# Guidance of both images in one pass over two column tiles, and gathers written out without an index copy

## The diff under test

In `guidance` the weights are padded to 64 columns, and the two images' matmuls of a tap stand next to each other, one writing partitions 0 to 63 of the same accumulator, the other 64 to 127. One copy, three turns, and one set of softmax and split operations then serve both images; the three bf16 parts lie interleaved in one tile. The two buffer sets now alternate over the chunks, the loop is written out, and a chunk's turning back is ordered after the next chunk's turning. In layer 3 the six chunks of a job are written out, and the gathers read their indices from the job's own index tile. The removed lines of the four engine bodies are those printed above.

```diff
@@
 TAPS = 9
 NG = NB * TAPS
 NA = 4 * TAPS
+NGP = 64
 CODES = 8192
 GROUPS = 8
@@
-    SLOTS = 2
+    SLOTS, M = 2, B * TPC
     with ExitStack() as ctx:
-        gps = [tools.ps(ctx, "g_ps", [P, 512])[0:NG, 0:CH] for _ in range(SLOTS)]
-        gtp = [tools.ps(ctx, "gt_ps", [P, 512])[:, 0:CH].rearrange("p (t n) -> p t n", t=TPC)
-               for _ in range(SLOTS)]
-        wap = [tools.ps(ctx, "wa_ps", [P, 1024], BF16)[0:3 * NA, 0:CH] for _ in range(SLOTS)]
-        wbp = [tools.ps(ctx, "wb_ps", [P, 1024], BF16)[0:3 * TAPS, 0:CH] for _ in range(SLOTS)]
+        gps = [tools.ps(ctx, "g_ps", [P, 512])[:, 0:CH] for _ in range(SLOTS)]
+        gtp = [tools.ps(ctx, "gt_ps", [P, 512])[:, 0:CH] for _ in range(SLOTS)]
+        wap = [tools.ps(ctx, "wa_ps", [P, 1024], BF16)[0:3 * NA, 0:B * CH] for _ in range(SLOTS)]
+        wbp = [tools.ps(ctx, "wb_ps", [P, 1024], BF16)[0:3 * TAPS, 0:B * CH] for _ in range(SLOTS)]
         gsb = tools.sb(ctx, "g_sb", [P, SLOTS, CH])
-        mx = tools.sb(ctx, "g_max", [P, SLOTS, TPC * NB])
-        e = tools.sb(ctx, "g_exp", [P, SLOTS, TPC * NB, TAPS])
-        den = tools.sb(ctx, "g_den", [P, SLOTS, TPC * NB])
-        res = tools.sb(ctx, "g_res", [P, SLOTS, TPC, NG])
-        wa = tools.sb(ctx, "w_a", [P, SLOTS, TPC, 3, NA], BF16)
-        wb = tools.sb(ctx, "w_b", [P, SLOTS, TPC, 3, TAPS], BF16)
-        zeroed = tools.sem(ctx, "g_sb_zeroed")
+        mx = tools.sb(ctx, "g_max", [P, M * NB])
+        e = tools.sb(ctx, "g_exp", [P, SLOTS, M * NB, TAPS])
+        den = tools.sb(ctx, "g_den", [P, M * NB])
+        res = tools.sb(ctx, "g_res", [P, M, NG])
+        w3 = tools.sb(ctx, "w_split", [P, SLOTS, M, NG, 3], BF16)
         cast = tools.sem(ctx, "cast")
         conv_done = tools.sem(ctx, "conv_done")
-        gps_free = tools.sem(ctx, "gps_free")
         g_saved = tools.sem(ctx, "g_saved")
         turned = tools.sem(ctx, "turned")
-        step = [tools.sem(ctx, f"soft_step{b}") for b in range(SLOTS)]
+        step = tools.sem(ctx, "soft_step")
         shifted = tools.sem(ctx, "shifted")
         exped = tools.sem(ctx, "exped")
         split_done = tools.sem(ctx, "split_done")
         back = tools.sem(ctx, "turned_back")
         saved = tools.sem(ctx, "weights_saved")
-        STEPS = 12
+        STEPS = 7
         block = ctx.enter_context(nc.Block())
         @block.gpsimd
         def _(pool):
-            pool.memset(gsb[:], 0.0).then_inc(zeroed, 1)
             beside.pool(pool)
         @block.sync
@@
         @block.tensor
         def _(pe):
...
+            def conv(r, s):
+                pe.wait_ge(g_saved, r + 1)
                 for t in range(TAPS):
...
+                    for b in range(B):
+                        at = b * PADDED + r * (ROWS * WP) + (t // 3) * WP + t % 3
+                        win = xpad[:, bass.ds(at, ROWS * WP)].rearrange("p (r w) -> p r w", w=WP)[:, :, 0:W]
+                        mm = pe.matmul(gps[s][b * NGP:(b + 1) * NGP, :], w_guide[:, t, :], win,
+                                       start=t == 0, stop=t == TAPS - 1)
                 mm.then_inc(conv_done, 1)
...
+            def turn(r, s):
+                pe.wait_ge(g_saved, SLOTS + r + 1)
+                pe.wait_ge(shifted, r + 1)
+                for t in range(TPC):
+                    mm = pe.transpose(gtp[s][:, t * P:(t + 1) * P], gsb[:, s, t * P:(t + 1) * P], ident)
+                mm.then_inc(turned, 1)
+            def turn_back(r, s):
+                pe.wait_ge(split_done, 1 + r + 1)
+                pe.wait_ge(saved, r + 1)
                 for b in range(B):
...
                     for t in range(TPC):
...
+                        w = w3[:, s, B * t + b].rearrange("p k n -> p (k n)")
+                        at = slice(b * CH + t * P, b * CH + (t + 1) * P)
+                        pe.transpose(wap[s][:, at], w[:, 0:3 * NA], ident_b)
+                        mm = pe.transpose(wbp[s][:, at], w[:, 3 * NA:3 * NG], ident_b)
+                mm.then_inc(back, 1)
+            pe.sem_inc(g_saved, SLOTS)
+            for r in range(SLOTS):
+                conv(r, r)
             pe.wait_ge(cast, 1)
...
+            for r in range(NCH):
+                turn(r, r % SLOTS)
+                if r:
+                    turn_back(r - 1, (r - 1) % SLOTS)
+                if r + SLOTS < NCH:
+                    conv(r + SLOTS, r % SLOTS)
+            turn_back(NCH - 1, (NCH - 1) % SLOTS)
         @block.scalar
         def _(act):
...
+            def save(r, s):
+                act.wait_ge(conv_done, r + 1)
+                act.wait_ge(turned, r + 1)
+                act.copy(gsb[:, s, :], gps[s]).then_inc(g_saved, 1)
+            def exp(r, s):
+                act.wait_ge(shifted, SLOTS + r + 1)
+                act.activation(e[:, s], e[:, s], ACT.Exp).then_inc(exped, 1)
+            def keep(r, s):
+                act.wait_ge(back, SLOTS + r + 1)
+                for to, ps in ((wta, wap[s]), (wtb, wbp[s])):
+                    cp = act.copy(to.rearrange("p (b n) -> p b n", b=B)[:, :, r * CH:(r + 1) * CH],
+                                  ps.rearrange("p (b n) -> p b n", b=B))
+                cp.then_inc(saved, 1)
+            act.sem_inc(turned, SLOTS)
+            act.sem_inc(saved, SLOTS)
+            for r in range(SLOTS):
+                save(r, r)
+            for r in range(NCH):
+                exp(r, r % SLOTS)
+                if r:
+                    keep(r - 1, (r - 1) % SLOTS)
+                if r + SLOTS < NCH:
+                    save(r + SLOTS, r % SLOTS)
+            keep(NCH - 1, (NCH - 1) % SLOTS)
+            act.wait_ge(saved, SLOTS + NCH)
         @block.vector
         def _(dve):
@@
             for sel, identities in (a_sel, b_sel):
                 dve.tensor_copy(sel[:], bc(identities[:], P)).then_inc(cast, 1)
...
+            dve.sem_inc(shifted, SLOTS)
+            dve.sem_inc(back, SLOTS)
+            dve.sem_inc(split_done, 1)
+            for r in range(NCH):
+                s = r % SLOTS
+                def chained(n, ins):
+                    ins.then_inc(step, 1)
+                    dve.wait_ge(step, STEPS * r + n)
+                dve.wait_ge(turned, SLOTS + r + 1)
+                dve.wait_ge(shifted, SLOTS + r)
+                g = gtp[s].rearrange("p (m c) -> p m c", m=M)[:, :, 0:NG].rearrange("p m (n k) -> p m n k", k=TAPS)
+                chained(1, dve.tensor_reduce(mx[:], g, AX, ALU.max))
+                dve.tensor_tensor(e[:, s].rearrange("p (m n) k -> p m n k", m=M), g,
+                                  bc(mx.rearrange("p (m n) -> p m n", m=M), TAPS), ALU.subtract).then_inc(shifted, 1)
+                dve.wait_ge(exped, r + 1)
+                chained(2, dve.tensor_reduce(den[:], e[:, s], AX, ALU.add))
+                chained(3, dve.reciprocal(den[:], den[:]))
+                dve.wait_ge(split_done, 1 + r)
+                chained(4, dve.tensor_tensor(res.rearrange("p m (n k) -> p (m n) k", k=TAPS), e[:, s],
+                                             bc(den[:], TAPS), ALU.mult))
+                dve.wait_ge(back, r + 1)
+                high, mid, low = (w3[:, s, :, :, n] for n in range(3))
+                chained(5, dve.tensor_copy(high, res[:]))
+                chained(6, dve.tensor_tensor(res[:], res[:], high, ALU.subtract))
+                chained(7, dve.tensor_copy(mid, res[:]))
+                dve.tensor_tensor(low, res[:], mid, ALU.subtract).then_inc(split_done, 1)
 POOLED = 4
@@
     with ExitStack() as ctx:
-        w_guide = tools.sb(ctx, "w_guide", [P, TAPS, NG])
+        w_guide = tools.sb(ctx, "w_guide", [P, TAPS, NGP])
         w_scale = tools.sb(ctx, "w_scale", [P, NB + 1, P])
         gb = tools.sb(ctx, "gamma_beta", [P, 2])
         ident_b = tools.sb(ctx, "ident_b", [P, P], BF16)
@@
         fold = fold_ps[:, 0:TAPS * P].rearrange("p (k c) -> p k c", c=P)
         wps = fold_ps[:, TAPS * P:TAPS * P + TPC * TAPS * CORNERS]
-        idx = [tools.sb(ctx, "chunk_index", [P, TPC * TAPS], U32) for _ in range(2)]
         quads = [tools.sb(ctx, "quads", [P, TAPS, QUAD]) for _ in range(TPC)]
         sampled = [tools.sb(ctx, "sampled", [P, TAPS, P]) for _ in range(TPC)]
         turned = [tools.sb(ctx, "sampled_t", [P, 3 * P]) for _ in range(3)]
@@
         pos_ready = tools.sem(ctx, "pos_ready")
         corner_step = tools.sem(ctx, "corner_step")
         index_ready = tools.sem(ctx, "index_ready")
-        idx_ready = tools.sem(ctx, "idx_ready")
         quads_in = [tools.sem(ctx, "quads_in") for _ in range(TPC)]
         weighted = tools.sem(ctx, "weighted")
         folded = tools.sem(ctx, "folded")
@@
         def _(pool):
             apart = Apart(pool, pool_spare)
-            def chunk(j, r, par):
+            def chunk(j, r):
                 apart.wait_ge(index_ready, chunk_no(j, r) + 1)
-
-                pool.tensor_copy(idx[par][:], index[j % B][:, bass.ds(r * (TPC * TAPS), TPC * TAPS)])\
-                    .then_inc(idx_ready, 1)
```

(40 more changed lines are left out.)

## What the kernel has to compute

```python
# layer 0
guidance = conv3x3(gn(x), W_cat)                 # 128 -> 45 channels: 5 dilations x 9 taps
for i, d in enumerate((1, 6, 12, 24, 36)):
    w = softmax(guidance[:, 9*i:9*(i+1)], axis=1)
    outs.append(sum over the 9 taps k of shifted(x, d, k) * w[:, k:k+1])
x = x + batch_norm(conv1x1(concat([x] + outs), W_scale))
...
# layer 3, twice for each image
offset = conv3x3(x, off_w) + off_b               # 18 channels: dy, dx of 9 taps
sampled = bilinear(x, position + offset)         # 9 taps x 4 corners for each pixel
out = relu(group_norm(einsum('bckhw,ock->bohw', sampled, dw)))
```

## Where the time went without the edit

| | before |
|---|---|
| time, median of 3 runs | 1830.86 us (1829.26 to 1832.03) |
| profiled execution, its own time | 1834.46 us |
| span of the profiled execution | 1832.7 us |
| TensorE busy | 1267.0 us (69%) |
| VectorE busy | 1493.5 us (81%) |
| ScalarE busy | 426.8 us (23%) |
| GpSimd busy | 1044.8 us (57%) |
| gathers of layer 3 (L1620) | 648, 624.1 us busy, mean 963 ns, idle before them 213.5 us |
| mean granted TensorE clock | 0.853 of full speed |

### Its profile

The page is one execution under the profiler, slowest core; times in us unless marked ns, Lnnn a source line. Parts: engine busy times, 40 slices in busy tenths (PEclk is TensorE's granted clock), DMA queues, the critical chain, the costliest instruction groups (busy, mean ns, idle before and its releaser), DMA issues. The chain is left out here.

```text
span 1832.7 us, 22006 instructions
## 1 busy us (share of the span) xinstructions
PE 1267.0 (69%) x5900; PEld 741.2 (40%) x5900; DVE 1493.5 (81%) x1936; ACT 426.8 (23%) x1318; POOL 1044.8 (57%) x973
## 2 busy tenths in 40 slices
PE   4889999769988888997156576547574666536443
PEld 1335555434443434443122444443443344335443
DVE  5347867679999999999858987988888977988777
ACT  2224000122343433333220221122121221111111
POOL 5106867412345443435707777777777777777772
PEclk9889999879999999999568798769787788866766
DMA  4002000000111111112155787778776777777673
GB/s 150 12 23 71 1 1 0 0 14 25 40 41 52 51 50 39 41 30 55 49 154 160 222 244 235 219 206 258 219 239 205 235 224 242 218 227 207 201 206 113
DMA packets 104581, 227.96 MB, mean 124 GB/s; under 512 B 16362, under 2 KB 54122, under 8 KB 104242
## 3 DMA queue, kind: packets, MB, share of 16 engines
q0 software_dynamic: 59328, 191.30, 35.3%
q1 hardware_dynamic: 45170, 35.75, 6.3%
HBM read 204.92 MB, written 22.07 MB: 124 GB/s over the span
## 5 line engine op out<-in xcount | busy, mean ns | idle before, releaser
L1620 POOL DMA_INDIRECT quads<-corners,chunk_index x648 | 624.1, 963 | 213.5 <-issue 187.9
L1079 DVE SCALAR_TENSOR_TENSOR run<-score,nc,run 128x512 f32<-128x512 f32 x504 | 348.1, 738 | 28.2 <-PE score L947 21.8
L1385 PE MATMUL sampled_t_ps<-ident,sampled 128*128 128x128 f32 x648 | 144.9, 375 | 248.8 <-DVE sampled L1600 226.2
L1593 DVE TENSOR_TENSOR quads<-fold_ps,quads 128x3456 f32<-128x3456 f32 x72 | 269.8, 3747 | 0.0
L945 PE MATMUL score<-zh,ch 128*128 (+1 forms) x576 | 220.1, 382 | 53.6 <-DVE run L1079 47.9
L651 POOL TENSOR_TENSOR prod_acc<-prod_acc,prod_pool 128x752 f32<-128x752 f32 (+8 forms) x112 | 149.1, 1331 | 144.1 <-DVE prod_pool L624 136.7
L946 PE MATMUL score<-zl,ch 128*128 (+1 forms) x576 | 219.2, 380 | 0.0
L947 PE MATMUL score<-zh,cl 128*128 (+1 forms) x576 | 219.1, 380 | 0.0
L1385 PEld LDWEIGHTS sampled_t_ps<-ident,sampled 128*128 128x128 f32 x648 | 101.6, 190 | 279.7 <-DVE sampled L1600 134.4
L1391 PE MATMUL mixed_ps<-sampled_t,w_tap 128*128 128x128 f32 x1296 | 210.7, 334 | 0.0
L1391 PEld LDWEIGHTS mixed_ps<-sampled_t,w_tap 128*128 128x128 f32 x1296 | 208.7, 253 | 0.0
(11 more groups left out here) (175 smaller groups left out, 1725.7 us busy)
## 6 DMA issues: line engine op xcount, KB each, us to landing
corners<-x_turned SPq DMA_DIRECT2D x72, 192.0 KB, 4.2
quads<-corners,chunk_index POOLq DMA_INDIRECT x648, 3.7
corners<-x_turned SPq DMA_DIRECT2D x8, 576.0 KB, 7.0
codes_t<-in_codes_t SPq DMA_DIRECT2D x8, 512.0 KB, 3.5
codes_n<-in_codes SPq DMA_DIRECT2D x8, 512.0 KB, 3.5
x<-in_x SPq DMA_DIRECT2D x2, 1152.0 KB, 6.6
out<-x SPq DMA_DIRECT2D x4, 576.0 KB, 3.4
w_tap<-in_w_tap SPq DMA_DIRECT2D x2, 576.0 KB
```

What stands on the lines that cost most here:

```text
L1079: dve.scalar_tensor_tensor(r, score[SLOT[k]][:], nc2[:, m:m + 1], r, ALU.add, ALU.max).then_inc(dve_took, 1)
L1385: mm = pe.transpose(tps[at % 2][:, k * P:(k + 1) * P], sampled[u][:, 3 * g + k, :], ident)
L1593: dve.tensor_tensor(q[:, :, 1:, :], bc(w[:, :, 1:], P), q[:, :, 1:, :], ALU.mult).then_inc(weighted, 1)
L1620: pool.indirect_dma_start(quads[u][:, k, :], None, table[j].rearrange("n s c -> n (s c)"), bass.IndirectOffsetOnAxis(idx[par][:, at:at + 1 ...
```

## Timing with the edit

New time over old: 0.9631, so faster.

The changed kernel takes 1764.65 us (median of 8 runs, 1761.6 to 1767.74) against 1831.77 us for the kernel before in the same comparison. The ratio is 0.9631, with a 95% interval of 0.962 to 0.9642: 67 us, or 3.7%, are gone. The spans of the two profiled executions differ by 69.2 us (1832.7 to 1763.5).

A forecast was written before the change was run, and what follows sets the result against it. It took TensorE to pace guidance and GpSimd's gathers to pace layer 3: 1830.9 - 21 (layer 3) - 39 (guidance) gives about 1771 us. Range 1757 to 1798 us, eight times in ten; faster 0.95.

The forecast's parts named there:

- TensorE paces guidance, and a chunk's convolution halves: Guidance: with overlapping column tiles a chunk's convolution falls from two times 6.00 to about 6 us, a chunk to about 9.
- Guidance saves 42 us by the sum of its parts: Guidance: parts of 13, 20, 18, 11 and 7 us sum to 69 us, against 111 to the first spread.
- deduction for imperfect overlap: Guidance: the saving of 42 us was taken as 39, in case the two column tiles overlap imperfectly.
- the first two convolutions: Guidance: first part of the 69 us sum, put at 13 us.
- the two slow chunks: Guidance: part of the 69 us sum, two chunks slowed beside the codebook split, put at 20 us.
- the two at TensorE's pace: Guidance: part of the 69 us sum, two chunks paced by TensorE, put at 18 us.
- the rest: Guidance: 11 us for the last two chunks at VectorE's pace, their convolutions already made, and 7 for the tail.
- If the tiles don't overlap: Guidance: a chunk stays at 15 us, guidance saves only some 12 us, and the time is near 1798 us.
- Two chunks, not one, would now meet the split: Guidance: VectorE's small operations take up to 2.04 us beside the codebook split; two chunks may meet it, 20 us.
- GpSimd paces layer 3: Layer 3: without the copy a chunk's end costs 1.25 us, not 2.14; 0.9 us saved at 24 ends, about 21 us.
- The 0.30 us of issue between gathers stays: Layer 3: the 0.30 us of issue per gather stays, since these gathers had fixed addresses already.
- each written-out gather waits 0.1 us more for its instructions: Layer 3, strongest way to end slower (slower: 0.03): 648 gathers wait 0.1 us more, costing 65 us, near 1836 us.

## Afterwards

### Why the prediction was right

It was right in direction, in mechanism and within its range; its middle, 1771 us, was 6 us too slow. The main cause of the measured gain of 67 us: in guidance TensorE paces the chunks, and two images' matmuls placed in the two column halves of its array run at the same time. With the weights padded to 128 columns, so that two matmuls can't share the array, the kernel took 1791.73 us instead of 1763.28, so the overlap alone is worth 28.5 us. The rest is some 16 us from the other changes in guidance and some 24 us from the index copies that GpSimd no longer makes in layer 3; the three add up to 67 us within the spread of the runs.

1. *TensorE paces guidance, and a chunk's convolution halves.* Right. A convolution of two images takes 6.03 us instead of two times 6.00, and 11.88 without overlap. The chunk's period fell from 15.1 to 8.40 us; the forecast was about 9. The Trainium skill, "TensorEngine Tiling (Array Packing)", section "Tiling Modes", says that different tiles can load weights and multiply in parallel; the trace agrees, at 6.03 against 11.88 us.

2. *Guidance saves 42 us by the sum of its parts, and 39 with a deduction for imperfect overlap.* The sum was right, the deduction was not: the next block's first matmul came 43.3 us earlier, and the two halves together took 6.03 us where one image took 6.00. That the sum came so close is partly luck. Its parts missed by 1 to 2.3 us each and nearly cancelled: the first two convolutions took 14.2 us and not 13, the two slow chunks 21.7 and not 20, the two at TensorE's pace 16.8 and not 18, and the rest 15.7 and not 18. This term was 4.3 us too low and the copies' 3, which makes up the difference.

3. *If the tiles don't overlap, guidance saves only some 12 us.* Too low: without overlap the next block's first matmul still came 16.2 us earlier than before. Some 12 of these are a stall in the first chunk. There GpSimd's codebook split slowed VectorE: one chunk took 27.6 us, and 15.08 with the split moved ahead of guidance, where guidance lasted 99.4 us instead of 111.6. In the kernel before, TensorE turns a chunk's weights back, and waits for them, ahead of the second image's next convolution; so a slow VectorE held it up, by 9.4 us of waits in that chunk. The codebook's loads are not what slowed it: in the changed kernel a cast and a subtraction took 1.18 and 2.15 us beside the split while DMA moved nothing. In the changed kernel without overlap, which turns a chunk back after the next chunk's turning, TensorE had no such wait ahead of its last convolution. The other 4 us are the shorter chunks, 14.11 us instead of 15.08. The prediction took a chunk at 15 us without overlap and shows no working for its 12 us.

4. *Two chunks, not one, would now meet the split: 20 us.* Nearly right: they took 9.9 and 11.75 us by VectorE's operations, the second with a convolution of 8.28 us at a granted clock of 0.72, after TensorE had idled 3.6 us behind the slowed VectorE. Against two chunks at 8.40 that is 4.9 us lost, so with overlap the split costs TensorE time again. VectorE's casts were slowed (1.11 us against 0.41 afterwards), and so were its subtractions in the split of the weights (2.23 against 0.44), while its reductions stayed at 0.41 to 0.44. The Trainium skill, "GPSIMD Engine Reference", section "1. Specifications", says that GpSimd shares its interfaces to SBUF, the on-chip buffer, with VectorE, with contention for VectorE's instructions in a two-port mode or with two inputs from that buffer. The trace agrees for the subtractions: those with two inputs from SBUF took 2.23 us, and the one that reads PSUM, the accumulators, took 0.44 beside the same split. The casts have one input, and whether they run in a two-port mode no run shows.

5. *GpSimd paces layer 3, and each of 24 chunk ends loses 0.9 us: 21 us.* Right, and a little low. With the change of layer 3 alone the kernel was 24.1 us faster, and the gathers' stretch fell from 840.7 to 820.3 us. The first copy was mis-sized: it lies after an idle wait for the indices and took 2.33 us, with 0.98 more before the first gather, so it was worth 3.3 us and not 0.9. With the copies back but the chunks still written out, the kernel lost about 21 us again, so it was the copy and not the loop. The profile of the kernel before puts 10.9 us of GpSimd's idle time at the gathers down to VectorE, which frees their buffers; without the copies 3.0 us of this were left, so most of it was the wait for the copy too.

6. *The 0.30 us of issue between gathers stays, and at worst each written-out gather waits 0.1 us more for its instructions.* The first part was right and the second didn't happen: gathers still start every 1.25 us. The 0.1 us was an assumption that no row bears out.

### What to carry to other kernels

When a matmul's output needs at most half of the columns and another independent one stands beside it, put the two into different column halves and order them in turn, pass by pass: here that made two convolutions take the time of one (6.03 us against 6.00). On an engine that paces a stage, look at what it does between its main instructions: a copy of 0.22 us cost 0.9 us at every chunk's end, since the next instruction had to wait for it. Before a stage's idle time is put down to its own order, look at what another engine runs beside it.

### What was not expected of the hardware

Matmuls of the two column halves seem to have overlapped even when they weren't in turn: with nine taps of one image and then nine of the other a chunk's convolution took 10.60 us, against 11.88 with no column halves, and seven weight loads came in 0.84 us where the images meet. Which matmuls ran side by side there was not resolved. The gathers at the start of layer 3, beside VectorE's first operations there, took up to 3.0 or 3.1 us instead of 0.95 in every kernel, and the first copy of 27 indices 2.33 us instead of 0.22; the cause of this was not tested.
